# Sixteen-wide heads worked four at a time in three attention stages

**Profile.** One profiled execution on the slowest core, in us unless ns is written; L12 is line 12 of the kernel. 1 busy time (PEld: TensorE's weight loads), 2 busy tenths in 40 slices (PEclk: granted clock), 3 DMA queues, 4 the chain that ended last, 5 costly groups with the idle time before them and its releaser, 6 DMA issues.

```text
span 2017.8 us, 45992 instructions
## 1 busy us (share of the span) xinstructions
PE 1820.3 (90%) x12684; PEld 1352.6 (67%) x12684; DVE 1126.3 (56%) x4123; ACT 891.0 (44%) x2881; POOL 652.1 (32%) x1003
## 2 busy tenths in 40 slices
PE   4999999999998878899999988999999997799997
PEld 3777677777776756667777656666666665566765
DVE  1444555555555236667777554565655553477776
ACT  1444444444443234544444445555555542244443
POOL 0222222222222113333433244544554541133332
PEclk8889999999999878889999999999999988899999
DMA  7900003000000210000000043333433320000000
GB/s 176 193 9 0 0 28 107 8 8 8 8 0 5 94 60 1 3 9 21 14 15 30 11 144 101 105 97 109 125 105 108 105 71 20 9 17 11 15 11 19
DMA packets 72660, 99.83 MB, mean 49 GB/s; under 512 B 10264, under 2 KB 69502, under 8 KB 72062
## 3 DMA queue, kind: packets, MB, share of 16 engines
q1 hardware_dynamic: 72574, 98.78, 18.1%
HBM read 63.20 MB, written 35.56 MB: 49 GB/s over the span
## 4 chain that ended last, share of the span: by engine, by line
PE 72%; issue 9%; DVE 6%; ACT 5%; DMA 4%; POOL 2%; SPq 1%; DVEq 1%; ACTq 0%; POOLq 0%; PEldq 0%
PE ps_job L1340 32%; PE ps_scores L1456 10%; PE ps_turned L1464 9%; PE ps_scores L1453 5%; PE ps_out L1497 5%; PE ps_job L1483 5%; PE ps_turned L1483 4%; DMA skew_xl<-bd_stage 2%; DVE biased L1150 1%; PE ps_out L1340 1%; ACT probs L891 1%; DMA skew_sa<-biased 1%; PE ps_job L1374 1%; ACT bd_stage L814 1%; DVE ctx_z L1015 1%
## 5 line engine op out<-in xcount | busy, mean ns | idle before, releaser
L774 POOL TENSOR_SCALAR probs<-probs,rr 112x375 f32<-112x375 f32 (+1 forms) x768 | 401.3, 523 | 1079.6 <-DVE rr L1155 1079.2
L891 ACT ACTIVATE probs<-biased,mx 112x375 f32<-112x375 f32 (+1 forms) x640 | 332.9, 520 | 613.1 <-DVE mx L1150 590.1
L960 DVE COPY probs_T<-ps_turned 125x336 f32<-125x336 f32 (+1 forms) x768 | 322.5, 420 | 190.9 <-PE ps_turned L1464 186.9
L1464 PE MATMUL ps_turned<-ident,probs 112*125 112x112 f32 (+1 forms) x1792 | 336.5, 281 | 31.6 <-ACT att_T L814 19.1
L1464 PEld LDWEIGHTS ps_turned<-ident,probs 112*125 112x125 f32 (+1 forms) x1792 | 259.8, 183 | 128.9 <-issue 33.9
L1456 PE MATMUL ps_scores<-kT,qz 128*112 128x375 f32 (+1 forms) x768 | 274.2, 443 | 12.4 <-DVE mx L1150 11.0
L1150 DVE CUSTOM_DVE_ANT_0 biased<-ps_scores,w 112x375 f32<-112x375 f32 x256 | 138.7, 542 | 145.4 <-PE ps_scores L1453 144.8
L739 POOL TENSOR_TENSOR bd_stage<-bd_stage,content_mask 112x486 f32<-112x486 f32 x128 | 168.3, 1334 | 96.3 <-DVE bd_stage L1063 96.3
L1453 PE MATMUL ps_scores<-kT,qz 64*112 64x375 f32 (+1 forms) x768 | 146.9, 460 | 11.9 <-DVE mx L1150 11.9
L960 DVE COPY kT<-ps_job 128x375 f32<-128x375 f32 (+1 forms) x192 | 96.1, 501 | 107.5 <-PE ps_job L1340 106.7
L1456 PEld LDWEIGHTS ps_scores<-kT,qz 128*112 128x112 f32 x768 | 115.5, 186 | 51.2 <-DVE mx L1150 16.3
(11 more groups left out here) (159 smaller groups left out, 3173.9 us busy)
## 6 DMA issues: line engine op xcount, KB each, us to landing
skew_xl<-bd_stage SPq DMA_DIRECT2D x128, 212.6 KB, 2.8
w<-skew_xl SPq DMA_DIRECT2D x128, 164.1 KB, 2.6
ctx_in<-in_ctx SPq DMA_DIRECT2D x32, 375.0 KB
skew_ca<-ff_out SPq DMA_DIRECT2D x1, 3402.0 KB, 38.5
w<-skew_ca SPq DMA_DIRECT2D x1, 2625.0 KB, 26.3
region_b<-in_L_xattn_sa_wkv SPq DMA_DIRECT2D x1, 2048.0 KB, 9.7
region_a<-in_L_xattn_ca_wkv SPq DMA_DIRECT2D x1, 2048.0 KB, 29.3
region_b<-in_L_xattn_ff_w SPq DMA_DIRECT2D x2, 1024.0 KB, 6.9
```

The costliest lines, as they stand in the source:

```text
L774: nc.gpsimd.tensor_scalar(pb[0:S, k, 0:s.NK], pb[0:S, k, 0:s.NK], rr[0:S, k:k + 1], 1.0, ALU.mult, ALU.mult).then_inc(sems["normed"], 1)
L891: nc.scalar.activation(pb[0:S, k, 0:s.NK], src, ACT.Exp, bias=mx[0:S, k:k + 1], scale=1.0 if s.bias == "none" else -1.0, accum_out=rs[0:S, ...
L960: return nc.vector.tensor_copy(out, in_)
L1464: last = pe.transpose(psT[h % 2][0:s.CW, c * S:(c + 1) * S], pb[0:S, h % 4, c * s.CW:(c + 1) * s.CW], ident[0:S, 0:S])
```

**Starting point.**

- median of three runs: 2012.53 us (2008.02 to 2015.04)
- the profiled execution: 2020.07 us, span of its profile 2017.8 us
- PE busy: 1820.3 us, 90% of the span
- PE weight loads busy: 1352.6 us, 67%
- DVE busy: 1126.3 us, 56%
- ACT busy: 891.0 us, 44%
- POOL busy: 652.1 us, 32%
- granted TensorE clock, mean: 0.955 of full speed

**Computes.**

```python
# per batch element (8 of them): S=112 query rows, D=256, context of J=375 rows, 16 heads
x = attention(ln(x), ln(x)) + x                 # "sa",  heads 64 wide
x = attention(ln(x), ln(context)) + x           # "ca",  heads 64 wide
# layer 1: heads 16 wide
f = relu(ln(x) @ w1 + b1) @ w2 + b2             # "dff"
x = x + causal_attention(ln(x), ln(x))          # "dsa": 112 keys, causal and padding mask
x = x + attention(ln(x), ln(context)) + f       # "ded": 375 keys, no mask
# layer 2: heads 64 wide, relative positions    # "xl", then a feed-forward "xff"
# layer 3: heads 16 wide
x = rms(x + attention(rms(x), rms(context)))    # "rms": 375 keys, key mask
# attention, per head h:
#   scores = scale * q[h] @ k[h].T + mask ; p = softmax(scores) ; out[h] = p @ v[h] ; out @ wo
```

**Change tried.** It touches dsa, ded and rms only. A turn has 4 steps of four heads each.

- A query tile now holds, for each of two parities, the 16 rows of every second head; four score products of 32 partitions each go to four row groups of TensorE (`tile_position=(32*g, 0)`) and to four PSUM banks. The values are 32-wide blocks, four of them side by side in column groups (`tile_position=(0, 32*g)`).
- In dsa the mask is added to four heads with one instruction, the maximum taken with one, the subtraction of the maximum is an instruction of its own on GpSimd, and exponential, sum, reciprocal, scaling and the copy of the transposed probabilities are one instruction each for four heads.
- In ded and rms the mask addition, the exponential and the scaling stay one instruction for each head; ded, which took its maximum with a reduction, uses the fused addition with a tile of zeros. The reciprocal is one for four heads. Of the 16 copies of transposed probabilities, 8 are on VectorE and 8 on ScalarE.
- The output projection comes once for a batch element. The jobs of the 16-wide stages go through one PSUM bank, in fixed places of the turn. The normalisation of the context stays on VectorE.
- The zeroing of the tile of value blocks on GpSimd covers 1536 columns, where it covered 6144.

The core of the diff:

```diff
@@ -71,13 +71,40 @@
         self.NC = 1 if self_kv else NC
         self.CW = S if self_kv else CW
         self.scale = {"sa": 0.125, "ca": 0.125, "xl": 0.125, "dsa": D ** -0.5, "ded": D ** -0.5, "rms": hd ** -0.5}[name]
-        self.schedule()
+        if hd == 64:
+            self.schedule()
+        else:
+            self.lag = 2 if self_kv else 1
+            self.order = ([("X", 0), ("QK", 0), ("QK", 1), ("V", 0), ("V", 1)] if self_kv else
+                          [("X", 0), ("C", 0), ("C", 1), ("Q", 0), ("K", 0), ("V", 0), ("Q", 1), ("K", 1), ("V", 1)])
...
+        if self.self_kv:
+            return [("V", 1)] if (n, place) == (1, 3) else []
+        return [("V", 1)] if (n, place) == (0, 3) else []
+    def next_jobs(self, into, n, place):
+        if into.self_kv:
+            table = {(2, 0): [("X", 0)], (2, 3): [("QK", 0)], (3, 0): [("QK", 1)], (3, 3): [("V", 0)]}
+        elif self.self_kv:
+            table = {(2, 0): [("X", 0)], (2, 1): [("C", 0)], (2, 2): [("C", 1)], (2, 3): [("Q", 0)],
+                     (3, 0): [("K", 0)], (3, 3): [("V", 0), ("Q", 1), ("K", 1)]}
+        else:
+            table = {(1, 1): [("X", 0)], (1, 2): [("C", 0)], (1, 3): [("C", 1)], (2, 0): [("Q", 0)],
+                     (2, 1): [("K", 0)], (2, 3): [("V", 0)], (3, 0): [("Q", 1)], (3, 1): [("K", 1)]}
+        return table.get((n, place), [])
     def schedule(self):
-        cost = dict(Q=4, K=9, V=6, E=1, BD=7, QKV=12) if self.split else dict(Q=4, K=12, V=13, QKV=12, KV=8)
+        cost = dict(Q=4, K=9, V=6, E=1, BD=7, QKV=12)
         when, order = {}, []
-        hd16 = self.hd == 16
         def put(job, slot):
...
+        qz = sb("qz", [P, 8, S])
+        qp = sb_both("qp", [P, 1024])
...
+        psS4 = ctx.enter_context(nc.psum_tensor("ps_four", [P, 2048], F32))
+        psS16 = [psS4[:, 512 * k:512 * (k + 1)] for k in range(4)]
+        psS = psS16[0:2]
+        psJ = psS16[2:4]
         psT = [ctx.enter_context(nc.psum_tensor(f"ps_turned{k}", [P, 512], F32)) for k in range(2)]
-        psO = ctx.enter_context(nc.psum_tensor("ps_out", [P, 512], F32))[:, 0:D]
-        psJ = [ctx.enter_context(nc.psum_tensor(f"ps_job{k}", [P, 512], F32)) for k in range(NJ)]
-
-        psA = {16: psJ[NJ - 1][:, 0:S], 64: psT[0][:, NC * S:(NC + 1) * S]}
+        psO_bank = ctx.enter_context(nc.psum_tensor("ps_out", [P, 512], F32))
+        psO = psO_bank[:, 0:D]
+        psJ.append(ctx.enter_context(nc.psum_tensor(f"ps_job{NJ - 1}", [P, 512], F32)))
+        four = psS4[:, :].rearrange("p (g k) -> p g k", g=4)
+        psA = {16: psO_bank[:, D:D + S], 64: psT[0][:, NC * S:(NC + 1) * S]}
         psF = [psO, psJ[NJ - 1]]
...
+        vz = W[:, 0:1536].rearrange("p (c h f) -> p c h f", c=NC, h=H)
+        pt8 = W[:, 1536:1536 + 8 * NC * S].rearrange("p (k n) -> p k n", k=8)
+        tb4 = W[:, 4224:4224 + 4 * J].rearrange("p (k n) -> p k n", k=4)
+        pb8 = v64[:, 0:8 * J].rearrange("p (k n) -> p k n", k=8)
+        ptg = W[:, 1536:1536 + 16 * S].rearrange("p (n g k) -> p n g k", n=4, g=4)
+        tbg = W[:, 4224:4224 + 16 * S].rearrange("p (n g k) -> p n g k", n=4, g=4)
...
+        def turning(s, b, before, n):
+            out = []
+            if before:
+                lag = before[0].lag
+                if before[0] is s:
+                    out += [(*before, 4 + n - lag)] if n < lag else []
+                elif n == 0:
+                    out += [(*before, k) for k in range(4 - lag, 4)]
+            if s and n >= s.lag:
+                out.append((s, b, n - s.lag))
+            return out
+        def jobs16(s, b, upcoming, n, place):
+            own = [(s, b, j) for j in s.own_jobs(n, place)] if s else []
+            return own + ([(*upcoming, j) for j in s.next_jobs(upcoming[0], n, place)] if upcoming else [])
+        def heads16(n):
+            t, u = n // 2, n % 2
+            return [8 * t + 2 * g + u for g in range(4)]
         def shifts_of(s, b, before, upcoming, i):
...
+            def attn16(s):
+                def probs_scaled(s, b, n):
+                    wait(pool, s, "recips", b, n + 1)
+                    half = n % 2 * 4
+                    if s.self_kv:
+                        nc.gpsimd.tensor_tensor(pbg[0:S, n, :, :], pbg[0:S, n, :, :],
+                                                rr8[0:S, half:half + 4].unsqueeze(2).to_broadcast([S, 4, S]),
+                                                ALU.mult).then_inc(sems["normed"], 1)
+                        return
+                    carry_wait(pool)
+                    for g in range(4):
+                        k = half + g
+                        nc.gpsimd.tensor_scalar(pb8[0:S, k, :], pb8[0:S, k, :], rr8[0:S, k:k + 1], 1.0,
+                                                ALU.mult, ALU.mult).then_inc(sems["normed"], 1)
+                def lower(s, b, n):
+                    wait(pool, s, "maxed", b, n + 1)
+                    half = n % 2 * 4
+                    nc.gpsimd.tensor_tensor(tbg[0:S, n, :, :], tbg[0:S, n, :, :],
+                                            mx8[0:S, half:half + 4].unsqueeze(2).to_broadcast([S, 4, S]),
+                                            ALU.subtract).then_inc(sems["lowered"], 1)
+                def turn(s, b, before, upcoming):
+                    for n in range(4 if s else 1):
+                        if s and s.self_kv:
+                            lower(s, b, n)
+                        if n == 0 and before:
+                            probs_scaled(*before, 3)
+                        elif n:
+                            probs_scaled(s, b, n - 1)
+                        if n == 0 and upcoming:
+                            power(*upcoming)
+                        if n == s_residual(s) and s.name != "rms":
+                            residual(s, b)
...
+                def exp(s, b, i):
+                    k = i % 8
+                    wait(act, s, "maxed", b, i + 1)
+                    wait(act, s, "turned", b, back(s, b, i - 7))
+                    nc.scalar.activation(pb8[0:S, k, :], tb4[0:S, i % 4, :], ACT.Exp, bias=mx8[0:S, k:k + 1], scale=-1.0,
+                                         accum_out=rs8[0:S, k:k + 1]).then_inc(sems["exped"], 1)
+                def exp_four(s, b, n):
+                    wait(act, s, "lowered", b, n + 1)
+                    wait(act, s, "turned", b, n - 3)
+                    nc.scalar.activation(pbg[0:S, n, :, :], tbg[0:S, n, :, :], ACT.Exp).then_inc(sems["exped"], 1)
+                def turned_copy(s, b, i):
+                    wait(act, s, "turned", b, i + 1)
+                    if s.self_kv:
+                        wait(act, s, "pv", b, i - 3)
+                        copy(ptg[0:S, i, :, :], psT[i % 2][0:S, 0:4 * S].rearrange("p (g k) -> p g k", g=4)).then_inc(sems["turned_out_a"], 1)
+                        return
+                    wait(act, s, "pv", b, back(s, b, i // 4 - 1))
+                    copy(pt8[0:CW, i % 8, :], psT[1][0:CW, 0:NC * S]).then_inc(sems["turned_out_a"], 1)
+                def att(s, b, n):
+                    if n % 2 == 0:
+                        return
+                    wait(act, s, "pv", b, n + 1)
+                    wait(act, s, "projected", b, 0)
+                    copy(at[:, n // 2, :], psA[16]).then_inc(sems["att_out"], 1)
...
+                def turn(s, b, before, upcoming):
+                    for n in range(4 if s else 1):
+                        due_t = turning(s, b, before, n)
+                        if n == 0 and before and before[0].self_kv and before[0] is not s:
+                            for s_, b_, k in due_t:
+                                turned_copy(s_, b_, k)
+                                att(s_, b_, k)
+                            due_t = []
+                        if s and not s.self_kv:
+                            exp(s, b, 4 * n)
+                        jobs(s, b, upcoming, n, 0)
+                        if s and not s.self_kv:
+                            exp(s, b, 4 * n + 1)
+                        for s_, b_, k in due_t[:1]:
+                            turned_copy(s_, b_, k if s_.self_kv else 4 * k + 1)
+                        jobs(s, b, upcoming, n, 1)
+                        if s:
+                            if s.self_kv:
+                                exp_four(s, b, n)
+                            else:
+                                exp(s, b, 4 * n + 2)
+                                exp(s, b, 4 * n + 3)
+                        for s_, b_, k in due_t[:1]:
+                            if not s_.self_kv:
+                                turned_copy(s_, b_, 4 * k + 3)
+                        jobs(s, b, upcoming, n, 2)
+                        for s_, b_, k in due_t[:1]:
+                            att(s_, b_, k)
+                        for s_, b_, k in due_t[1:]:
+                            turned_copy(s_, b_, k)
+                            att(s_, b_, k)
+                        jobs(s, b, upcoming, n, 3)
...
```

(226 more changed lines are left out.)

201 lines of the change are left out of this document (98 added, 103 removed).

**After the run.** The kernel now needs 4.1% more time.

The changed kernel takes 2096.41 us (median of four runs, 2088.20 to 2103.41) against 2013.78 us before: the ratio is 1.0413 with a 95% interval of 1.0368 to 1.0458. The profiled execution has a span of 2101.6 us. TensorE's busy time fell from 1820.3 to 1753.6 us and VectorE's from 1126.3 to 1020.5 us, and yet 83 us were added.

A forecast was written before the change was run, and what follows sets the result against it. The prediction took TensorE to bound ded and rms before, then three equally loaded engines there and GpSimd in dsa. 2012.5 us less 118 (ded and rms) and 48 (dsa) gave 1846 us, range 1775 to 1930.

The forecast's parts named there:

- That TensorE bounds ded and rms before: In ded and rms before the change, TensorE is busy 49.5 and 49.3 of 50 us; an element takes 31.4 us.
- That four score products side by side cost a quarter: 16-wide scores: 274.2 us on the whole array, about 70 four abreast; value products, 130.8 us, should halve.
- That the sum of these, 270 us, leaves TensorE's work: On TensorE, some 205 us of scores and 65 of value products fall away; still TensorE-limited, the kernel would take 1743 us.
- That an element of ded or rms then takes 24 us: In ded and rms, three about equally loaded engines overlap incompletely: 24 us an element, 7.4 less, 118 us over 16.
- That dsa is limited by GpSimd at 13.5 us for an element: In dsa, GpSimd's scaling takes 5.8 us, subtracting the maximum about as much; an element gains 6 us, eight gain 48.
- The way in which it could end slower: Looser turns push the clock towards half speed: ded and rms elements 33 us, dsa gains nothing, kernel 2038 us; chance 0.07.

**Why the prediction was wrong.**

The prediction was 1846 us, range 1775 to 1930, with 0.90 for faster. The kernel takes 2096 us. The main cause is that ded and rms stopped being bound by an engine and became bound by a ring that closes once for four heads: scores, four additions, four exponentials, a copy queued on ScalarE behind the last two of them, the value products that wait for this copy, and the next scores behind those. It leaves TensorE idle for a quarter of the time in ded, and the gaps lower its clock from 1.00 to 0.77, which makes the ring longer. With that one copy moved ahead of two exponentials and nothing else changed, the kernel took 2013.5 us, 83 us less and level with the kernel before; with the next scores issued ahead of the value products it took 1997.2 us. That explains the loss against the kernel before. It doesn't explain the distance to 1846 us: in no run did an element of ded take less than 30.1 us, and what holds it there is open (TensorE waits there some 25 of 200 us for VectorE's maxima before it can make the next scores, a wait that no run took away).

- **That TensorE bounds ded and rms before: right.** It was busy for 198 of 200 us in ded, where an element took 30.9 us (31.4 in the prediction).
- **That four score products side by side cost a quarter: right in kind.** The 16-wide scores' busy time fell from 274.2 to 100.8 us (70 predicted), the value products' from 130.8 to 83.1 (65 predicted). Much of the excess is the clock: a group's scores take 0.90 us at full clock and 1.48 us at half, and with the next scores issued ahead of the value products, at a clock of 0.94 in ded, the two took 82.7 and 71.4 us.
- **That the sum of these, 270 us, leaves TensorE's work: too large.** TensorE's busy time over the kernel fell by 67 us, and by 152 us with the next scores issued ahead, at the higher clock. The busy time of single groups of matmuls overlaps that of their neighbours, so their differences can't be added: in ded before, TensorE's groups sum to 241 us in 198 busy ones, and with the next scores issued ahead to 165 us in 152. In that run this is 23.3 us of TensorE for an element of 30.6, where the prediction had 18.
- **That an element of ded or rms then takes 24 us: this step failed.** Loads of 18, 17 and 18 us on three engines were rounded up to 24 for a ring that doesn't overlap fully, and the ring itself was not laid out. It took 36.9 and 36.0 us. The orders in the diff show it: the value products ahead of the next scores on TensorE, and the copy behind the exponentials on ScalarE. Laid out by the times of one group of ded in the changed kernel it is: 1.8 us from the scores' start to the first addition, 3.4 us from there to the last (VectorE's copies of a transposed head and of the key job stand between), 1.3 us until the copy starts, 0.6 us until the value products start, 0.7 us until the next scores, which makes 7.8; the values' job, 12 matmuls between value products and scores, adds 2.6 us in every second group. Four groups are 4 x 7.8 + 2 x 2.6 = 36.4 us, close to the 36.9 measured and twice the load of 18 that the prediction had for an engine. The copy alone was not all of it: with it moved, an element of ded took 31.2 us and one of rms 30.2.
- **That dsa is limited by GpSimd at 13.5 us for an element: wrong.** It took 16.9 us, a gain of 2.4 instead of 6 us. GpSimd's two instructions for four heads cost 969 and 932 ns, 7.6 us for an element and less than the 11.6 assumed, but GpSimd waited 60.2 of 120 us for VectorE's maxima. That points to a chain of waits here too; no run tested it.
- **The way in which it could end slower: half right.** The prediction named a clock taken down by looser turns and the wait for whole groups, with 33 us for an element and 2038 us in all, and gave a slower end 0.07. It came out 3 to 4 us longer for an element and 58 us longer in all. With matmuls that only keep TensorE busy the clock in ded was 0.96, an element took 32.4 us and the kernel 2035.1 us. So the clock accounts for about 4.5 of the 6.0 us lost by an element. But it is no separate cause: with the copy moved, and with the next scores issued ahead, the clock came back by itself, to 0.90 and 0.94.

The Trainium skill ("TensorEngine Tiling (Array Packing)", "PSUM Bottleneck") states that tiling "speeds up TensorE but not PSUM evacuation". The traces agree: VectorE takes 0.54 us to add and find the maximum of a head, as it took before in ded for the maximum alone, and 0.50 us to copy a transposed head, where it took 0.49, and both stand in the ring.

Not tested: the 16 us lost on the way into rms (from the last addition of xl to the first mask of rms, 99.3 us before and 115.4 after), where the clock is 0.80 instead of 0.88 and the first element's jobs go through one bank.

**What to carry to other kernels.**

When a change takes work off the busiest engine, lay out the ring that remains: for each engine write down its order of one group, follow the waits from one group's first instruction to the next group's, and add the durations. If that sum is more than the largest load, the loads do not give the time. Put the instruction that feeds the next round ahead of all that can wait, and a copy for which another engine waits ahead of work for which nobody does. And read a group of heads as a longer ring than single heads: before, TensorE worked three to five heads behind, one head at a time, and was idle for only 2 of 200 us in ded.

**What was not expected of the hardware.**

- A gap acts twice. In ded, with no difference in TensorE's instructions, moving one ScalarE copy raised the granted clock from 0.77 to 0.90.
- In dsa, whose work and order are the same in all kernels after the change, the clock and the time differ between profiled executions: from the first to the last of its 32 additions it took 134.6 us in the changed kernel and with the next scores issued ahead (clock 0.76 and 0.77), but 151.6 us with the values' job moved behind the next scores (0.57), 151.5 us with the scores ahead and the query jobs moved to the place of the key jobs (0.55), 147.8 us with ScalarE's copy ahead of the exponentials (0.59) and 154.9 us with the filler matmuls in ded and rms (0.52). So an untouched stage can differ by 13 to 20 us. With the values' job moved, the profiled execution was 20 us longer than that of the changed kernel (2123.6 against 2103.4 us), and 17 us lie there. What decides it was not found.
